# Routing of the second expert stage done block by block, with its loop written out

**Profile.** The page is one execution under the profiler, slowest core; times in us unless marked ns, Lnnn a source line. Parts: engine busy times, 40 slices in busy tenths (PEclk is TensorE's granted clock), DMA queues, the critical chain, the costliest instruction groups (busy, mean ns, idle before and its releaser), DMA issues. The chain is left out here.

```text
span 1512.9 us, 23626 instructions
## 1 busy us (share of the span) xinstructions
PE 1329.7 (88%) x7572; PEld 1008.0 (67%) x7572; DVE 1072.2 (71%) x2211; ACT 921.6 (61%) x1391; POOL 878.7 (58%) x619
## 2 busy tenths in 40 slices
PE   8789999798788888779849999998898559999998
PEld 8767777456466566646638887886366448787786
DVE  5534454497599999969766666776577668777765
ACT  4467787653688887557536665555656436555554
POOL 4168888400599999922116776664155237665665
PEclk9689999899799999899779999999999679999999
DMA  7021111000000000040034346443100134444442
GB/s 254 1 58 42 49 42 35 2 2 1 1 1 0 2 0 0 0 169 2 2 75 128 127 127 176 128 128 108 77 1 1 57 88 128 124 133 122 131 123 86
DMA packets 51565, 103.34 MB, mean 68 GB/s; under 512 B 6248, under 2 KB 10928, under 8 KB 49936
## 3 DMA queue, kind: packets, MB, share of 16 engines
q1 hardware_dynamic: 51472, 102.17, 22.6%
HBM read 99.99 MB, written 2.16 MB: 68 GB/s over the span
## 5 line engine op out<-in xcount | busy, mean ns | idle before, releaser
L1562 POOL TENSOR_TENSOR RA<-RW 128x1024 f32<-128x1024 f32 x128 | 246.7, 1965 | 90.0 <-ACT RW L1523 87.8
L890 ACT ACTIVATE PS<-PS 128x512 f32<-128x512 f32 (+1 forms) x260 | 151.2, 582 | 211.5 <-PE PS L677 210.6
L995 POOL TENSOR_TENSOR l3f_hid_rest<-RW,l3f_hid_high 128x512 fp32r<-128x512 f32 x132 | 170.3, 1291 | 132.8 <-ACT l3f_hid_high L882 132.7
L995 POOL TENSOR_TENSOR l2f_hid_rest<-RW,l2f_hid_high 128x512 fp32r<-128x512 f32 x128 | 165.3, 1292 | 137.0 <-ACT l2f_hid_high L882 137.0
L995 POOL TENSOR_TENSOR l0f_hid_rest<-RW,l0f_hid_high 128x512 fp32r<-128x512 f32 x128 | 165.3, 1292 | 64.2 <-ACT l0f_hid_high L882 57.0
L948 DVE TENSOR_TENSOR RW<-RW,PS 128x512 f32<-128x512 f32 (+1 forms) x260 | 178.6, 687 | 10.6 <-DVE RW L943 0.9
L1593 PE MATMUL PS<-identf,RA 128*128 128x128 f32 x1024 | 140.7, 290 | 36.2 <-DVE RA L1484 32.0
L1593 PEld LDWEIGHTS PS<-identf,RA 128*128 128x128 f32 x1024 | 120.0, 148 | 70.9 <-DVE RA L1484 67.0
L1484 DVE SCALAR_TENSOR_TENSOR RA<-RA,RW,PS 128x1024 f32<-128x1024 f32 x128 | 156.9, 1277 | 12.0 <-ACT PS L1529 11.5
L948 DVE TENSOR_TENSOR RW<-RD,PS 128x512 f32<-128x512 f32 x128 | 87.9, 687 | 107.1 <-ACT PS L890 98.8
L1529 ACT ACTIVATE PS<-RA 128x1024 f32<-128x1024 f32 x128 | 130.1, 1026 | 54.3 <-DVE RA L1484 51.8
(11 more groups left out here) (352 smaller groups left out, 3306.2 us busy)
## 6 DMA issues: line engine op xcount, KB each, us to landing
RD<-l2f_kept SPq DMA_DIRECT2D x128, 256.0 KB, 3.6
RB<-l3f_kept SPq DMA_DIRECT2D x128, 256.0 KB, 3.8
RD<-l0f_kept SPq DMA_DIRECT2D x32, 256.0 KB, 3.1
RA<-in_w SPq DMA_DIRECT2D x2, 2048.0 KB, 10.7
RA<-in_wg SPq DMA_DIRECT2D x2, 1024.0 KB, 9.3
RA<-in_wu SPq DMA_DIRECT2D x2, 1024.0 KB, 11.3
RA<-in_wd SPq DMA_DIRECT2D x2, 1024.0 KB, 13.2
RC<-in_wg SPq DMA_DIRECT2D x1, 2048.0 KB, 8.8
```

Of the source, the lines that this page charges most:

```text
L890: act.activation(gate, gate, e.func, bias=st.bias).then_inc(e.acted, 1)
L995: pool.tensor_tensor(rest, hid, high, ALU.subtract).then_inc(e.hidden_ready, 1)
L1562: pool.tensor_tensor(*pair_scores(r, h), ALU.add).then_inc(added, 1)
```

**Old kernel.**

| | before |
|---|---|
| time, median of 3 (lowest to highest) | 1511.5 us (1510.49 to 1514.61) |
| profiled execution: its own time, its span | 1514.63 us, 1512.9 us |
| PE (TensorE matmuls) busy | 1329.7 us, 88% |
| DVE (VectorE) busy | 1072.2 us, 71% |
| ACT (ScalarE) busy | 921.6 us, 61% |
| POOL (GpSimd) busy | 878.7 us, 58% |
| mean granted TensorE clock | 0.937 of full speed |

**Task.**

```python
def _moe_group(x2, router_w, wg, wu, wd, top_k):      # 2048 tokens, 32 experts, hidden 64
    logits = x2 @ router_w
    scores = jax.nn.softmax(logits, axis=-1)
    expert_weights, expert_indices = lax.top_k(scores, top_k)
    ...
    gate = lax.ragged_dot(xs, wg, group_sizes)
    up = lax.ragged_dot(xs, wu, group_sizes)
    ys = lax.ragged_dot(jax.nn.silu(gate) * up, wd, group_sizes)
    ys = ys * flat_w[order][:, None]
    return jnp.zeros_like(x2).at[tok].add(ys)
out0 = _moe_group(x2, router_w0, wg0, wu0, wd0, TOP_K)
out1 = _moe_group(x2, router_w1, wg1, wu1, wd1, TOP_K)
out = (out0 * TOP_K + out1 * TOP_K) / (TOP_K + TOP_K)
```

**Patch.** One new class, `BlockRoute`, takes the place of `Route` in this stage. ScalarE copies the logits out of PSUM, one `tensor_reduce` finds all 32 row maxima (before, the first column of 32 `max` results served), one subtraction and one exponential cover all blocks. The rest (`max`, `max_index`, the mask, the sum, the scaling) is done for block 0 ahead of the loop and for blocks 1 to 3 in eight pieces, one behind each of steps 1 to 8 of the block ahead, in pass 0. The turn, the copy and the store of a block's weights come at steps 10, 10 and 14 of the block ahead. The loop is written out for all 8 (pass, block) pairs on every engine, with constants where there was a register.

```diff
@@ -787,8 +787,9 @@
         if self.parts:
-            for i in range(NB):
-                block(i, i, 0, self.passes[0], self.passes[0])
+            for g, steps in enumerate(self.passes):
+                for i in range(NB):
+                    block(g * NB + i, i, g, steps, steps if i else self.passes[max(g - 1, 0)])
             return
         for g, steps in enumerate(self.passes):
             before = self.passes[max(g - 1, 0)]
@@ -821,7 +822,7 @@
         first = isinstance(j, int) and j == 0
         if first:
             pe.wait_ge(e.nm.xl_ready, NB)
-        if e.later and isinstance(i, int) and g > 0:
+        if e.later and isinstance(i, int) and i == 0 and g > 0:
             e.later.need(pe, "pass", g)
         x = (e.XH[:, bass.ts(i, BLK)], e.XL[:, bass.ts(i, BLK)])
         for c, st in enumerate(steps):
@@ -842,8 +843,8 @@
                     r.turn(pe, 0)
                 else:
                     route_turn(pe, k, r)
-            if e.parts and i + 1 < NB and c == r.TURNED:
-                r.turn(pe, i + 1)
+            if e.parts and j + 1 < NB and c == r.TURNED:
+                r.turn(pe, j + 1)
             if c >= e.lag:
                 if c == e.lag and known(j, 1):
                     pe.wait_ge(e.acc_read, j)
@@ -893,8 +894,8 @@
                     r.store(act, 0)
                 else:
                     route_store(act, e.k, r)
-            if e.parts and i + 1 < NB and c == r.STORED:
-                r.store(act, i + 1)
+            if e.parts and j + 1 < NB and c == r.STORED:
+                r.store(act, j + 1)
             if c >= 1:
                 round_hidden(j, c - 1, steps[c - 1])
             elif known(j, 1):
@@ -948,11 +949,11 @@
             dve.tensor_tensor(place(e.HID, c, st), factor, PS[rows, e.GATE + c % e.gates, :],
                               ALU.mult).then_inc(e.weighted, 1)
             if late:
-                late(i, c)
+                late(j, c)
             if c == e.lag + 2 and known(j, 1):
                 add_sum(j, i - 1 if known(i, 1) else NB - 1)
-            if c == e.lag + 3 and g == len(e.passes) - 1 and not isinstance(i, int):
+            if c == e.lag + 3 and g == len(e.passes) - 1 and known(i, 1):
                 count_block(j, i - 1)
     e.blocks(dve, block)
@@ -971,7 +972,7 @@
             sp.wait_ge(r.wt_ready, q + 1)
             sp.dma_start(r.kept[:, bass.ts(q, BLK)], r.WT[:, bass.ts(q, BLK)]).then_inc(r.kept_ready[q], 16)
     for at, (g, i, c, n) in enumerate(e.spread_steps()):
-        if e.parts and i + 1 < NB and c == r.KEPT:
+        if e.parts and g == 0 and i + 1 < NB and c == r.KEPT:
             r.keep(sp, i + 1)
         if g == 0 and n == 0:
             sp.wait_ge(r.kept_ready[i], 16)
@@ -1650,15 +1651,92 @@
+class BlockRoute(Route):
+    PIECES = 8
+    STARTS, TURNED, STORED, KEPT = 1, 10, 10, 14
+    BANK = (4, 5, 4, 5)
+    def __init__(self, k, name):
+        super().__init__(k, name, E2, 2)
+        self.n = TPB * self.G
+        rows = lambda a: a.rearrange("p (r e) -> p r e", e=self.E)
+        self.W, self.L = rows(k.XT[:, 0:NT * 2 * E2]), rows(k.XT[:, NT * 2 * E2:2 * NT * 2 * E2])
+        self.T1, self.T2 = rows(k.RB[:, 5120:5376]), rows(k.RB[:, 5376:5632])
+        self.most = k.RB[:, 6176:6176 + self.R]
+        self.l_ready = k.sem(f"{name}_l_ready")
+    def scalar(self, act):
+        act.wait_ge(self.logits_ready, 1)
+        act.activation(self.L.rearrange("p r e -> p (r e)"), self.logits, ACT.Copy).then_inc(self.l_ready, 1)
+        route_exp(act, self)
+    def shift(self, dve, own):
+        dve.wait_ge(self.l_ready, 1)
+        own.settle(dve.tensor_reduce(self.most, self.L, AX.X, ALU.max))
+        dve.tensor_tensor(self.W, self.L, over(self.most, 2, self.E), ALU.subtract).then_inc(self.shifted, 1)
+    def vector(self, dve, own, q, piece):
+        k, n, half = self.k, self.n, self.n // 2
+        r0, r1 = n * q, n * (q + 1)
+        W, z, rz = self.W[:, r0:r1, :], self.z[:, r0:r1], self.rz[:, r0:r1]
+        iota = over(k.iota[:, 0:self.E], 1, n)
+        if piece in (0, 1):
+            for j in range(r0 + piece * half, r0 + (piece + 1) * half):
+                own.mark(dve.max(self.top[:, j, :], self.L[:, j, :]))
+            own.wait()
+        elif piece in (2, 3):
+            for j in range(r0 + (piece - 2) * half, r0 + (piece - 1) * half):
+                own.mark(dve.max_index(self.at[:, j, :], self.top[:, j, :], self.L[:, j, :]))
+            own.wait()
+        elif piece == 4:
+            own.mark(dve.tensor_tensor(self.T1, iota, self.at[:, r0:r1, 0:1].broadcast_to([P, n, self.E]),
+                                       ALU.is_equal))
+            own.settle(dve.tensor_tensor(self.T2, iota, self.at[:, r0:r1, 1:2].broadcast_to([P, n, self.E]),
+                                         ALU.is_equal))
+        elif piece == 5:
+            own.mark(dve.tensor_tensor(self.T1, self.T1, self.T2, ALU.add))
+            dve.wait_ge(self.exped, 1)
+            own.settle(dve.tensor_reduce(z, W, AX.X, ALU.add))
+        elif piece == 6:
+            own.mark(dve.tensor_tensor(W, W, self.T1, ALU.mult))
+            own.settle(dve.reciprocal(rz, z))
+            own.settle(dve.tensor_scalar(rz, rz, 0.5, None, ALU.mult))
+        elif piece == 7:
+            dve.tensor_tensor(W, W, over(rz, 2, self.E), ALU.mult).then_inc(self.w_ready, 1)
+    def turn(self, pe, q):
+        pe.wait_ge(self.w_ready, q + 1)
+        if q >= 2:
+            pe.wait_ge(self.wt_ready, q - 1)
+        for t in range(TPB):
+            w = self.W[:, bass.ts(TPB * q + t, self.G), :].rearrange("p r e -> p (r e)")
+            mm = pe.transpose(self.k.PS[0:self.G * self.E, self.BANK[q], bass.ts(t, P)], w, self.k.identf[:])
+        mm.then_inc(self.w_turned, 1)
+    def store(self, act, q):
+        act.wait_ge(self.w_turned, q + 1)
+        act.activation(self.WT[:, bass.ts(q, BLK)], self.k.PS[0:self.G * self.E, self.BANK[q], :],
+                       ACT.Copy).then_inc(self.wt_ready, 1)
+    def keep(self, sp, q):
+        sp.wait_ge(self.wt_ready, q + 1)
+        sp.dma_start(self.kept[:, bass.ts(q, BLK)], self.WT[:, bass.ts(q, BLK)]).then_inc(self.kept_ready[q], 16)
 def silu_experts(k):
-    nm, r = SplitNorm(k, "l2f", k.X, "RB", 8320, counted=True), Route(k, "l2f", E2, 2)
+    nm, r = SplitNorm(k, "l2f", k.X, "RB", 8320, counted=True), BlockRoute(k, "l2f")
     n = E2 * FH
     quarter = 3 * n // 4
     second = Pieces(k, "l2f_second", "RA", 3 * n, [(quarter, region, at) for region, at in (
         ("RB", 10368), ("RB", 10368 + quarter), ("RB", 10368 + 2 * quarter), ("RC", 3 * n))])
     job_steps = [1, 5, 9, 13]
     def jobs(j, i, g, c):
-        if g == 0 and not isinstance(i, int) and c in job_steps:
+        if g == 0 and known(i, 1) and c in job_steps:
             m = job_steps.index(c)
             return (i - 1) * 4 + m, tuple(a[:, bass.ts(i - 1, quarter // 3)] for a in second.pieces[m])
         return None
@@ -1668,7 +1746,7 @@
     for g, w in enumerate((k.l2f_first, second)):
         passes.append([Step(*(w.pair(m * n + c * P) for m in range(3)), spread=(E2 * g + 2 * c, 2))
                        for c in range(PAIRS)])
-    ex = Experts(k, "l2f", passes, ACT.Silu, nm, ("RD", 0), later)
+    ex = Experts(k, "l2f", passes, ACT.Silu, nm, ("RD", 0), later, parts=True)
     vec = k.sem("l2f_vector")
     with k.nc.Block() as block:
@@ -1693,13 +1771,20 @@
         def _(dve):
             own = Tally(dve, vec)
             nm.vector(dve, own)
-            route_top2(dve, k, r, own, None, renormalise=False)
-            experts_vector(dve, ex)
+            r.shift(dve, own)
+            for piece in range(r.PIECES):
+                r.vector(dve, own, 0, piece)
+            def late(j, c):
+                if j + 1 < NB and r.STARTS <= c < r.STARTS + r.PIECES:
+                    r.vector(dve, own, j + 1, c - r.STARTS)
+            experts_vector(dve, ex, late=late)
         @block.scalar
         def _(act):
             norm_scalar(act, k, nm, high=nm.high)
-            route_exp(act, r)
+            r.scalar(act)
             act.preload_act_table(ex.func)
             experts_scalar(act, ex, r)
```

**Estimate beforehand.** The prediction took a VectorE chain ahead of the loop and TensorE in it as the bounds. It summed -10.6 us, +1.5 for transposes and +0.5 for pieces to about -8.6, forecasting 1502.5 us, range 1499 to 1506.5.

**Outcome.** Run time went down by 0.52%.

| | before | after |
|---|---|---|
| time, median of the runs beside each other | 1515.02 us | 1506.75 us |
| profiled execution: its own time, its span | 1514.63, 1512.9 us | 1504.41, 1502.4 us |
| stage, from its first statistics operation to the last copy of its sum | 309.38 us | 302.67 us |

The ratio is 0.9948, 95% interval 0.9934 to 0.9963: 7.9 us less, between 5.6 and 10.0. In a second series of runs it was 0.9973 (0.9952 to 0.9993). The kernel before took 1515.0 us in the median of these runs, not the 1511.5 of its first three.

A forecast was written before the change was run, and what follows sets the result against it.

The forecast's parts named there:

- What bounds the stage: Whole stage: a chain of small VectorE operations bounds it ahead of the loop, TensorE in the loop.
- The chain, 10.3 us less, and 0.3 for storing one block only: Ahead of the loop: chain about 8.5 us in place of 18.8; storing one block's weights before the first read, perhaps 0.3 more.
- Twelve transposes in the loop, 1.5 us: In the loop that TensorE limits: the twelve transposes moved there add 1.5 us.
- Pieces, 0.5 us in all: In the loop: about 15 us of VectorE work behind 24 steps, mostly inside the slack; 0.5 us for pieces that don't fit.
- The slack: In the loop: VectorE waits 70.9 us for TensorE's matmuls over 124 steps, about 0.57 us a step.
- Reading the last expert stage as proof that pieces are cheap: Last expert stage, written out with similar pieces: 2.12 us a step against this loop's 2.10, so neither costs much.
- The sum, -8.6 us: Whole change: -10.6 us ahead of the loop, +1.5 for transposes, +0.5 for pieces, about -8.6 us.
- The predicted 1502.5 us, range 1499 to 1506.5: Whole kernel's time after the change; chances given: faster 0.91, same 0.06, slower 0.03.
- The rival, 1517 us with nothing hidden: In the loop: pieces add all 15 us, transposes 1.5, for 10.6 gained, giving 1517 us; chance of slower 0.03.

**Why the prediction was right in kind and off in size.**

**Main cause.** The kernel is faster since the routing of three of the four blocks of tokens left the path ahead of the loop over the experts and hides behind TensorE in it. The first multiplication that needs routing weights comes 10.56 us earlier, the loop gives 3.85 us back, and the stage is 6.71 us shorter. With the pieces of all blocks put back ahead of the loop and all else kept, the stage took 308.69 us against 309.38 before and 302.67 after, and the ratio to the kernel before was 0.9990 (0.9974 to 1.0006). So up to 6.0 us of the 6.7 come from having the pieces inside the loop. In that trace 1.2 us was lost to a longer wait for a load in pass 2, which differs from trace to trace; without it the move is worth 4.8 us and the new form of the routing 1.9.

**What bounds the stage** (a VectorE chain ahead of the loop, TensorE in it): right.

**The chain, 10.3 us less, and 0.3 for storing one block only:** right, 10.56 us. The forecast took a quarter of each full-size operation for one block in place of four. From the logits to the turn it was 18.83 us before and 8.86 after, so 9.97 less, and 0.6 us came from the shorter way from the turn to the first multiplication.

**Twelve transposes in the loop, 1.5 us:** right, a little high. With the transposes, copies and stores left in the loop and only the last piece, the scaling, on VectorE, blocks 1 and 2 took 33.6 us against 33.1, so 0.5 us for four transposes, and block 0 lost 0.33 us: 1.3 us in all.

**Pieces, 0.5 us in all:** this is the step that failed. They cost 2.5 us: 1.27 us in each of blocks 1 and 2 (34.87 us with them, 33.60 without) and nothing in block 0, which took 38.1 us from the first multiplication to the copy of its sum with them and without. The slack was counted for VectorE alone, 0.57 us a step, and the pieces as if each kept the time it has alone. But a comparison of two SBUF tensors that takes 0.41 us alone took 1.51 us under a subtraction of GpSimd, at the very step where VectorE also adds the block's sum (0.69 us), and TensorE then stood for 0.87 us. Moving that one GpSimd job a step later moved the hold-up to the mask addition (1.03 us for 0.42) and gave 34.4 us a block; moving it a step earlier, beside the index searches, removed it and gave 33.8. So about 1.07 us of the 1.27 is the hold-up. The other 0.2 us stays open: TensorE has no gap in those blocks.

The Trainium skill gives a reason for such a hold-up in SBUF — State Buffer, section "SBUF: two separate sides": VectorE and GpSimd share a pair of SBUF ports as an exclusive lock, which a VectorE operation with two SBUF inputs takes against a GpSimd operation that reads SBUF, and the other waits for the whole instruction. The trace agrees: the held-up comparison and, after the move, the mask addition each end 0.28 us behind the end of the subtraction. GpSimd was busy for 173.5 of the 260 us between 780 and 1040 us of the trace before, 67%, so an overlap of this kind was likely and belonged in the sum.

**Reading the last expert stage as proof that pieces are cheap:** half right. That stage's 69.9 us for 33 steps did bound the cost of written-out code, and the loop written out alone measured 309.1 us against 309.4. It did not bound the cost of pieces at one given step.

**The sum, -8.6 us:** the stage gained 6.7, since the pieces were 2 us dearer. Of 1515 us that is a ratio of 0.9956, and it lies between the two that were timed, 0.9948 and 0.9973. That the medians of the first series lie 8.3 us apart, close to the forecast 8.6, is luck: their difference holds scatter outside the stage, and the stage shows no such gain.

**The predicted 1502.5 us, range 1499 to 1506.5:** the median was 1506.75. Most of the distance to 1502.5 is not the change: the number stood on 1511.5 us, the median of three runs, and the same kernel took 1515.0 in the longer series, 3.5 us more. Another 0.4 us is in the working, since 1511.5 less 8.6 is 1502.9. Single executions scatter by 9 us from lowest to highest in the changed kernel and by 12 in the one before (one of 4447 us left out), more than the change moves, and a range as narrow as 7.5 us around a median of three had no room for it.

**The rival, 1517 us with nothing hidden:** excluded. VectorE's work in the pieces, forecast at 15 us, cost 2.5.

**What to carry to other kernels.**

When work is moved from ahead of a loop into it, count the gain as the part of the chain that leaves the path, and check the price at the one step where most things meet, on every engine that shares something, not by the mean slack. An operation of VectorE on two SBUF tensors should be kept out of the time of GpSimd's SBUF operations; moving one GpSimd job by one step was worth 1.07 us in each of two blocks. Such a gain shows in the end time only if no later wait grows: in that trace a wait for a load in pass 2 was longer than in the changed kernel and took 1.4 of the 2.1 us. Look at it in several traces before you name a cause: with the pieces ahead of the loop, in a kernel hardly faster than the one before, it had grown too and took 1.2.

**What was not expected of the hardware.**

- The 256-element comparison on two SBUF tensors: 0.41 us alone, 1.51 us when GpSimd's 128x512 subtraction had started 0.25 us before it. It did not run slower in proportion, but ended 0.28 us behind the subtraction, as two other operations on two SBUF tensors did (0.59 us for 0.42, and 1.03 for 0.42). GpSimd's was stretched too, 1.48 us for 1.29, having started while the comparison ahead was still running. `FIND_INDEX8` on SBUF data was not held up at all beside the same subtraction (0.18 us each).
- In the first block of pass 2, behind the next stage's weights, VectorE waits in every trace, by the views for spread weights in all but one: 2.61 (the one that names TensorE) and 2.83 us in two traces of the changed kernel, 2.70 in the one before, 3.87 with the pieces ahead of the loop, and 4.08 with the GpSimd job a step earlier. The block takes 34.29, 34.47, 34.31, 35.50 and 35.73 us, so in these five each further us of wait is a us of the block. With most pieces left out of blocks 1 to 3 it was 3.04 and 35.05 us, 0.4 us beyond that. That the four large loads delay the small ones is argued from their place in the queue; it wasn't tried with the large loads moved.
